# Re-ordering the layer-norm and comparison work around the graph sums of a four-layer GNN kernel

### What is the reference?

```
x = LN(x + GCN2(x))            # two normalised neighbour sums (sum 0, sum 1)
x = LN(x + GRU(mean over in-neighbours, mean over out-neighbours, x))   # sum 2, gates
x = LN(x + MLP(concat(x, sum of edge_attr, u)))         # 256 -> 256 -> 256 -> 128
x = LN(x + SAGE2(x))           # two mean neighbour sums (sum 3, sum 4)
```

### What was edited?

It touches six places. Two looks go to the first chunk of sum 1 (LOOKS (1, 0)) and none stay in chunk 6 of sum 2. ScalarE reads the flag of the general case right ahead of sum 0, not ahead of the square root of the degrees. In the gates TensorE transposes groups 3 and 4 of norm 1 after chunks 6 and 7, each followed by the turn back of group 0 and 1; scaling of groups 1 and 2 of that norm is ScalarE's, inside chunks 6 and 7; the square root's table is loaded right after the gates. In the MLP group 3 of norm 2 is transposed after the result of chunk 6, group 4 after the result of chunk 7; VectorE scales group 2 ahead of leaky(1, 7), and takes the statistics of group 4 and the variances of part 1 after the MLP. ScalarE's first widening for sum 3 comes after deviations(2, 1).

```diff
-        LOOKS.update({(1, c): (2 * NC + c - 1,) for c in range(1, NC - 1)})
-        LOOKS.update({(2, c): (3 * NC + 2 * c - 4, 3 * NC + 2 * c - 3) for c in range(1, NC - 1)})
+        LOOKS.update({(1, c): (2 * NC + 1 + c,) if c else (2 * NC, 2 * NC + 1) for c in range(NC - 1)})
+        LOOKS.update({(2, c): (3 * NC + 2 * c - 2, 3 * NC + 2 * c - 1) for c in range(1, 6)})
...
-            return bank[7 if 2 * NC <= j < 3 * NC - 2 else 2 + j % 2]
+            return bank[7 if 2 * NC < j < 3 * NC else 2 + j % 2]
...
-        ACT_SCALES = ((0, 1, 2, 3, 4, 5), (0, 2), (3, 4), (0, 1, 2, 3, 4, 6))
+        ACT_SCALES = ((0, 1, 2, 3, 4, 5), (0, 1, 2), (3, 4), (0, 1, 2, 3, 4, 6))
...
@@ ScalarE
             nc.scalar.activation(small[:, 0:1], mean_w[:, :], ACT.Sqrt)
-            taken = flag_of(act)
             act.wait_ge(s["in_ready"], 1)
...
             act.wait_ge(s["w_in"], 14 * 16)
+            taken = flag_of(act)
...
                 if c == 5:
                     deviations(1, 0)
+                if c == 6:
+                    scaled(1, 1)
+                if c == 7:
+                    scaled(1, 2)
+            nc.scalar.activation(small[:, 0:1], mean_w[:, :], ACT.Sqrt)
...
+            act.wait_ge(s["bu_made"], 1)
             keep_back(1, 1)
-            scaled(1, 2)
-            act.wait_ge(s["bu_made"], 1)
             hidden(0, 0)
             keep_back(1, 2)
-            nc.scalar.activation(small[:, 0:1], mean_w[:, :], ACT.Sqrt)
             deviations(1, 1)
...
             high_part(2, 2)
-            widen_set(3, 0, 0, 1)
             deviations(2, 1)
             act.wait_ge(s["l2_y"], NC)
+            widen_set(3, 0, 0, 1)
             scaled(2, 3)
@@ VectorE
-                if c == 6:
-                    scaled(1, 1)
...
+                if c == 7:
+                    scaled(2, 2)
                 leaky(1, c)
-                if c == 6:
-                    scaled(2, 2)
+                if c == 7:
+                    low_part(2, 3, 0)
                     statistics(2, 3)
-                if c == 7:
-                    statistics(2, 4)
-                    variances(2, 1)
...
-            low_part(2, 3, 0)
             low_part(2, 3, 1)
+            statistics(2, 4)
+            variances(2, 1)
+            low_part(2, 3, 2)
             scales(2, 1)
-            low_part(2, 3, 2)
             statistics(2, 5)
@@ TensorE
-                    if c in (2, 3, 4):
-                        node_group(1, c - 2, "gate_y", chunks_for[c - 2])
+                    if c in (2, 3, 4, 6, 7):
+                        k = (2, 3, 4, 6, 7).index(c)
+                        node_group(1, k, "gate_y", chunks_for[k])
...
-                    if c == NC - 1:
-                        back_group(1, 0)
-                        node_group(1, 3, "gate_y", chunks_for[3])
-                        back_group(1, 1)
+                    if c in (6, 7):
+                        back_group(1, c - 6)
...
             hidden1(0)
-            node_group(1, 4, "gate_y", chunks_for[4])
             back_group(1, 2)
             node_group(1, 5, "gate_y", NC)
...
                 if c == NC - 1:
-                    node_group(2, 3, "y_made", NC + chunks_for[3])
                     hidden2(c)
...
-                if c == NC - 1:
-                    node_group(2, 4, "y_made", NC + chunks_for[4])
...
+                if c == 7:
+                    node_group(2, 3, "y_made", NC + chunks_for[3])
-            for k in (5, 6):
+            for k in (4, 5, 6):
                 node_group(2, k, "y_made", NC + chunks_for[k])
```

### What did one profiled run look like?

One profiled execution on the slowest core, in us unless ns is written; L12 is line 12 of the kernel. 1 busy time (PEld: TensorE's weight loads), 2 busy tenths in 40 slices (PEclk: granted clock), 3 DMA queues, 4 the chain that ended last, 5 costly groups with the idle time before them and its releaser, 6 DMA issues.

```text
span 796.4 us, 18491 instructions
## 1 busy us (share of the span) xinstructions
PE 708.1 (89%) x7630; PEld 634.2 (80%) x7630; DVE 581.7 (73%) x882; ACT 330.9 (42%) x590; POOL 25.5 (3%) x44
## 2 busy tenths in 40 slices
PE   4476787888879999899989998999979999999994
PEld 2376777877879999899979997655559997799994
DVE  6999999999966877778877774786595453145654
ACT  0365555566654323422462233373353323332243
POOL 4600000000000000000000000000000000000000
PEclk9768899999979999999999999999999999999997
DMA  4455667777612000000000000000010000000001
GB/s 103 122 161 152 187 204 224 187 197 202 163 45 55 1 1 2 0 1 1 1 23 1 1 1 2 1 14 1 0 28 0 0 0 1 1 1 1 1 27 55
DMA packets 48320, 43.14 MB, mean 54 GB/s; under 512 B 25989, under 2 KB 30759, under 8 KB 48167
## 3 DMA queue, kind: packets, MB, share of 16 engines
q1 hardware_dynamic: 35660, 39.80, 17.8%
q10 hardware_dynamic: 11932, 0.81, 1.0%
q0 software_dynamic: 640, 1.29, 0.5%
HBM read 39.08 MB, written 2.00 MB: 52 GB/s over the span
## 4 chain that ended last, share of the span: by engine, by line
PE 75%; DVE 12%; issue 5%; SPq 3%; ACT 2%; DMA 2%; DVEq 0%
PE bank L1877 21%; PE bank L1878 21%; PE bank L1792 4%; PE bank L1808 3%; PE bank L1796 3%; DVE early L1149 2%; PE bank L2109 2%; PE bank L1753 2%; PE bank L2117 2%; PE bank L2033 1%; PE bank L2163 1%; PE bank L2164 1%; PE bank L1939 1%; PE bank L1890 1%; DVE early L1154 1%
## 5 line engine op out<-in xcount | busy, mean ns | idle before, releaser
L1877 PE MATMUL bank<-stage,f_hi 125*128 125x392 f32 x1000 | 348.8, 349 | 7.1 <-issue 5.1
L1878 PE MATMUL bank<-stage,f_lo 125*128 125x392 f32 x1000 | 342.4, 342 | 0.0
L1232 DVE CAST stage<-counts 125x2352 fp32r<-125x2352 uint8 x120 | 164.4, 1380 | 79.0 <-PE bank L1878 78.9
L1877 PEld LDWEIGHTS bank<-stage,f_hi 125*128 125x128 f32 x1000 | 189.7, 190 | 9.2 <-issue 7.7
L859 ACT ACTIVATE stage<-counts 125x1568 fp32r<-125x1568 uint8 x80 | 108.1, 1351 | 204.3 <-PE bank L1878 204.3
L1878 PEld LDWEIGHTS bank<-stage,f_lo 125*128 125x128 f32 x1000 | 189.5, 189 | 0.6
L1792 PE MATMUL bank<-early 128*128 128x125 bf16 x625 | 77.1, 242 | 34.9 <-issue 27.2
L814 ACT ACTIVATE counts<-bank 125x500 uint8<-125x500 f32 (+1 forms) x157 | 81.6, 596 | 45.6 <-PE bank L1796 41.7
L1792 PEld LDWEIGHTS bank<-early 128*128 128x128 bf16 x625 | 68.5, 111 | 38.8 <-issue 38.7
L1149 DVE TENSOR_TENSOR early<-tmp 128x5000 bf16<-128x5000 bf16 (+1 forms) x32 | 86.2, 2695 | 0.0
L1796 PE MATMUL bank<-early 128*128 128x75 bf16 x625 | 76.6, 219 | 1.2 <-issue 1.2
(11 more groups left out here) (256 smaller groups left out, 827.9 us busy)
## 6 DMA issues: line engine op xcount, KB each, us to landing
wb<-in_edge_attr SPq DMA_DIRECT2D x95, 256.0 KB, 3.1
rowb<-in_edge_attr SPq DMA_DIRECT2D x30, 256.0 KB, 3.2
wa<-in_x SPq DMA_DIRECT2D x12, 125.0 KB
out<-wl SPq DMA_DIRECT2D x6, 250.0 KB
tmp<-in_dst SPq DMA_DIRECT2D x63, 4.0 KB, 3.0
tmp<-in_dst ACTq DMA_DIRECT2D x62, 4.0 KB, 2.6
eaT<-eaT SPq DMA_DIRECT2D x1, 784.0 KB, 6.2
wb<-in_L_gnn_w_ih SPq DMA_DIRECT2D x1, 384.0 KB, 3.6
```

The lines of the kernel that those rows point to most:

```text
L1232: nc.vector.tensor_copy(set_buffer(u, m), counts[:, SETS[u][0]:sum(SETS[u]), chunk(pair * 2 + off)]).then_inc(s["set_d_ready"], 1)
L1877: mm(bank[h][:, 0:CH], f_hi[:, first + k, :], rhs[:, k, :], start=(first + k == 0), stop=False)
L1878: last = mm(bank[h][:, 0:CH], f_lo[:, first + k, :], rhs[:, k, :], start=False, stop=(first + k == HI - 1))
```

### How fast was the old version?

| what | value |
|---|---|
| time, median of 3 runs | 798.12 us (797.69 to 799.47) |
| profiled execution | 798.12 us, span 796.4 us |
| TensorE matmul busy | 708.1 us (89%) |
| VectorE busy | 581.7 us (73%) |
| ScalarE busy | 330.9 us (42%) |
| chain that ended last | 75% TensorE, 12% VectorE, 5% issue, 2% ScalarE |
| the two matmul lines of the sums | 42% of the chain |

### What did the forecast say?

TensorE was taken to bound the kernel nearly everywhere, except where a sum or stage begins and the order of waits decides. Terms 2 - 1 + 1 + 2 + 3 = +7 us, less some slack, gave 804.3 us, range 799.5 to 808.

### Faster or slower?

The kernel now needs 1.4% more time.

The changed kernel takes 809.43 us (median of 4 runs, 809.37 to 810.81), the kernel before 798.8 us beside it (797.69 to 799.58): a ratio of 1.0143, with a 95% interval of 1.0124 to 1.0163. It is 10.6 us slower by the medians. All 23 executions of the changed kernel lie between 807.30 and 813.16 us, and the quotient of the two medians alone is 1.0133. The direction was as forecast; the size lies above the range of 799.5 to 808.

The account below looks back on a forecast made before the run.

Parts of the forecast that it names:

- Gates: End of the gates: group 3's transpose delays chunk 7 from 522.2 to near 525.7 us; about 2 us stay, +2 us.
- transposes that came later are then already done, so about 2 of the 3.5 us stay: Gates: transposes done before chunk 7 need not follow it, so only about 2 us of its 3.5 us delay remain.
- Start of sum 1: Two looks of about 2.2 us each precede keeping chunk 0, so chunk 1's widening is ready late: +2 us.
- Sum 2: Two looks of about 1 us vanish ahead of the flag, where TensorE waited 1.0 us: -1 us.
- End of the MLP: MLP to sum 3: late last result, variances and widening delay sum 3's low parts by 3 to 4 us: +3 us.
- The flag read: Sum 0: ScalarE's flag read precedes the first widening, which was ready just in time: +0.5 to 1 us.
- slack that was not there: Whole kernel: overlooked slack may take back some of the +7 us, giving 804.3 us.
- The strongest way to the other side: Gates and MLP ends: moved work fills TensorE gaps (4 and 6 us), plus flag's 1 us: near 794 us; faster overall 0.13.

### Why the prediction had the sign right and the size wrong

The main cause of the slowdown is that TensorE, which takes its work in the order of the program, was made to wait where it had not, in four places, and that in two of these places, sum 1 and the end of the gates, work at the lower clock cost some 3.0 us more. The largest place is the end of the gates: the transpose of group 3 now stands ahead of gate chunk 7, into a bank that ScalarE has yet to read. TensorE waited 3.65 us there and not 0.95, then ran 3.6 us at a granted clock of 0.53, and the way from sum 2 to the MLP's first result grew by 4.86 of the 10.9 us lost up to the start of sum 3. With TensorE's order there put back and all else as changed, that way fell from 55.58 to 51.40 us and the kernel took 805.97 us, 1.0083 of the time before where the changed kernel takes 1.0143. That one move put into the kernel before, and nothing else, made it 802.13 us, where it takes 799.24 beside it, with the same wait (3.66 us) and the same fall (0.56).

Point by point:

- **Gates: said +2 us, measured +4.86.** The wait was foreseen well: the bank free at 524.8 us, and chunk 7 some 3.5 us later (3.7 in the trace). The step that failed is "transposes that came later are then already done, so about 2 of the 3.5 us stay". All of the added wait stays, 2.7 us, since the work moved is TensorE's own and has to be done in either place. ScalarE's new order there (scaling of two more groups, and a table load of 1.28 us ahead of the copy back of group 1) adds some 0.6 us more: with TensorE's order alone put back, the stretch was still 0.68 us longer than before. Beside the waits the clock was not in the sum at all: with both waits at the end of the gates filled with unread products the clock stayed at 1.00 and the stretch was 53.99 us and not 55.58, so 1.6 us are the clock.
- **Start of sum 1: said +2 us, measured +4.12.** The wait of TensorE behind the two looks that now stand in chunk 0 was 1.80 us, as foreseen. Left out were the TensorE side of two more looks in this sum (transposes, 4.35 us busy in sum 1 and not 3.50) and the clock, 1.42 us: that much shorter was sum 1 in the one profile that had the same wait and a granted clock of 0.98 over the sum, not 0.96. With the looks put back sum 1 took 82.51 us (82.68 before).
- **Sum 2: said -1 us, measured -2.42.** The wait of 1.0 us ahead of the flag went, as foreseen. The transposes of the looks that left sum 2 give some 0.9 us more (2.94 us busy and not 3.84). Some 0.5 us is not accounted for.
- **End of the MLP: said +3 us, measured +3.37.** Right in size and in the order of events: the last result waits 2.49 us because the scaling of group 2 precedes the last leaky, the variances come late, and ScalarE's widening comes behind them. The clock fell here too (0.57 over 4 us), but it cost nothing: with five unread products put into TensorE's first wait in the gates it stayed at 1.00 at the start of sum 3, and that stretch took the same 16.48 us, as TensorE then waited 1.53 us longer for VectorE. With the end of the MLP put back the kernel took 806.73 us (1.0099), and these two stretches were as before to 0.02 us.
- **The flag read: said +0.5 to 1 us, measured 1.02 us** as a wait of TensorE in the trace. It was not run by itself.

So the places and their signs were right, and the terms of the gates, of sum 1 and of sum 2 were mis-sized. The sum was 7 us, lowered to 6.2 for slack that was not there. Without the clock the same places come to about 7.9 us (0.95, 2.7, -2.42, 3.3 and 3.37), which is near 806.7 us and inside the range; within that the gates are 1.3 and sum 1 is 0.7 us above what was said, and sum 2 1.4 below, which is luck. The clock, put at nothing, adds 3.0 us (1.4 in sum 1, 1.6 in the gates), and this carries the time out of the range. The strongest way to the other side, gaps of TensorE filled by the moved work, did not come about: the moved work needs what other engines make only at that moment. The gaps were also smaller than the 4 and 6 us that it reckoned with: in the kernel before TensorE is idle for 2.1 us from 516 to 541 us of the span and for 3.4 us from 580 to 601.

The rival causes were tested. ScalarE's load as the cause of the loss in the gates falls with the 51.40 us and with the one move alone. That the lower clock costs nothing beside the wait falls for the gates with the two filled waits, and holds for the start of sum 3. With only the first wait in the gates filled (five unread products ahead of the transpose of group 3), gate chunk 7 ran at 1.00, but the clock fell 10 us later behind the wait of 1.79 us, and the kernel took 810.84 us. What decides behind which wait the clock falls stays open. The 1.42 us of sum 1 rest on one profile of five with the same work and the same wait of 1.80 us (85.38 us, against 86.64 to 86.87 in the other four), so they are not shown to belong to that wait.

### What carries over to other kernels?

When work of an in-order engine is moved earlier, ask what it waits for there; a wait ahead of the engine that sets the time is lost in full, and "the work is done then" gives nothing back, since that work was owed anyway. On TensorE ask for the lower clock behind a wait too, and whether TensorE sets the time there: at the end of the gates, behind a wait of 3.65 us, it cost 1.6 us more; at the start of sum 3 the same fall cost nothing, because TensorE would have waited for VectorE in any case. And move an engine's share between stages with both ends in view: the looks gave 2.4 us in sum 2 and took 4.1 in sum 1.

### What did the runs show of the hardware that was not expected?

- The same wait of 1.79 us was followed by a full clock in the changed kernel and by 0.59 over 3.8 us in the one whose earlier wait had been filled. A filled wait can thus move the lower clock to a later place. The Trainium skill, page "TensorE: Matmul & The Clock Gate", section "Part 1: The HAM clock gate (the "warmup" mystery)", says that the default is the throttled state and that recent activity releases it; the traces agree with the two levels and with the fall behind idle time, but in these kernels the nearest wait alone does not tell whether the clock falls.
- Unread products in idle time shortened a stretch: seven more products of 128x392 at the end of the gates, and 1.59 us less from sum 2 to the MLP's first result. The kernel's time does not show it beyond the noise (1.0116, 1.0091 to 1.0142, against 1.0143, 1.0124 to 1.0163).
- Equal work did not get an equal clock. Sum 1 of the kernel before took 82.68 us at a granted clock of 0.98, and 81.14 us at 1.00 in the kernel with the one move, which changes nothing up to there. One fall more or less was worth 1.4 to 1.5 us in this sum.
- A table load of ScalarE took 1.28 us from 537.40; the activation ahead of it ended at 537.39, and a one-column activation began at 538.70, ahead of the copy at 538.80. The Trainium skill, page "ScalarE: Activation LUTs", section "What ACT_TABLE_LOAD costs", adds a drain of about the same length to every switch (2.66 us in all); the trace of this kernel shows no such gap, and the measurement decides.
